# Layer-one node operations between the one-hots of the count-matrix stage, and the one-hots as two wide bf16 operations a span

## The edit

The operations on all nodes between the first layer and the count matrices go, except those on the degrees. `pair_counts` does them in blocks of four tiles (the last two blocks have three and two tiles; seven blocks in all). A block has four parts, which VectorE does after the one-hots of the spans 12k+1, 12k+4, 12k+7 and 12k+10; ScalarE takes the square roots after its copies of a span. The 32 one-hot operations of a span become two. Both take the edge places as bf16 from a copy made once (`places`), and the number row is stored with each number twice, so that two neighbouring steps lie side by side as pairs. TensorE reads one one-hot out of these pairs, with a step of two elements, and waits once a span for the one-hots, not once for every four steps.

```diff
+    PACE = bk.SPANS // NB
+    for k, blk in enumerate(blocks):
+        for j in range(4):
+            part_at[PACE * k + 3 * j + 1] = (j, blk)
-        iota = net.sb(sc, "iota_half", [P, P], BF16)
+        iota = net.sb(sc, "iota_half", [P, P, 2], BF16)
-        OHS = net.sb(sc, "onehot_src", [P, 2, SPAN, P], BF16)
-        OHD = net.sb(sc, "onehot_dst", [P, 2, SPAN, P], BF16)
+        OHS = net.sb(sc, "onehot_src", [P, 2, SPAN // 2, P, 2], BF16)
+        OHD = net.sb(sc, "onehot_dst", [P, 2, SPAN // 2, P, 2], BF16)
+        places = net.sb(sc, "local_half", [P, 2, bk.S], BF16)
+        T = net.sb(sc, "block_tmp", [P, 4, D])
...
+                dve.wait_ge(net.loaded.sem, net.loaded.after(32))
+                dve.tensor_copy(places[:, :, :], local[:, :, :]).then_inc(net.dve_done.sem, 1)
...
+                def onehot(n, k, to):
+                    of = places[:, k, n * SPAN:(n + 1) * SPAN].rearrange("p (h e) -> p h e", e=2)
+                    return dve.tensor_tensor(to, wide(iota[:, :, :], 1, SPAN // 2), wide(of, 2, P), ALU.is_equal)
+
                 def onehots(i, b, n):
                     dve.wait_ge(counted.sem, counted.after(n + 1))
-                    for e in range(SPAN):
-                        col = slice(n * SPAN + e, n * SPAN + e + 1)
-                        dve.tensor_scalar(OHS[:, b, e, :], iota[:, :], local[:, 1, col], None, ALU.is_equal)
-                        ins = dve.tensor_scalar(OHD[:, b, e, :], iota[:, :], local[:, 0, col], None, ALU.is_equal)
-                        if e % GS == GS - 1:
-                            ins.then_inc(onehot_ready.sem, 1)
-
-                spans(onehots)
+                    onehot(n, 1, OHS[:, b, :, :, :])
+                    onehot(n, 0, OHD[:, b, :, :, :]).then_inc(onehot_ready.sem, 1)
+
+                def inverse(n, a, z):
+                    root, var = st[:, 0, a:z], st[:, 1, a:z]
+                    dve.wait_ge(rooted.sem, rooted.after(n + 1))
+                    link(dve.reciprocal(root, root))
+                    link(dve.tensor_tensor(var, var, root, ALU.mult))
+                    link(dve.tensor_tensor(var, var, root, ALU.mult))
+                    link(dve.tensor_scalar(var, var, -0.5, 1.5, ALU.mult, ALU.add))
+                    link(dve.tensor_tensor(var, var, root, ALU.mult))
+
+                def nodes(j, blk):
+                    b, a, z = blk
+                    t, y, x, h = T[:, 0:z - a, :], acc[:, a:z, 0:D], X[:, a:z, :], H[:, a:z, :]
+                    row = lambda v: wide(net.vec[v], 1, z - a)
+                    dev = wide(st[:, 1, a:z], 2, D)
+                    if j == 0:
+                        link(dve.tensor_tensor(y, y, row("bias0"), ALU.add))
+                        centre_rows(dve, link, y, h, t, st[:, :, a:z])
+                        dve.sem_inc(centred.sem, 1)
+                    if j == 1:
+                        inverse(2 * b, a, z)
+                        link(dve.tensor_tensor(t, t, dev, ALU.mult))
+                        link(dve.tensor_tensor(t, t, row("gamma0"), ALU.mult))
+                        link(dve.tensor_tensor(t, t, row("beta0"), ALU.add))
+                        link(dve.scalar_tensor_tensor(out=x, in0=t, scalar=0.0, in1=x, op0=ALU.max, op1=ALU.add))
+                    if j == 2:
+                        centre_rows(dve, link, x, h, t, st[:, :, a:z])
+                        dve.sem_inc(centred.sem, 1)
+                    if j == 3:
+                        inverse(2 * b + 1, a, z)
+                        link(dve.tensor_tensor(st[:, 1, a:z], st[:, 1, a:z], roots[:, 0, a:z], ALU.mult))
+                        link(dve.scalar_tensor_tensor(out=h, in0=t, scalar=0.0, in1=dev, op0=ALU.max, op1=ALU.mult))
+
+                def onehots_and_nodes(i, b, n):
+                    onehots(i, b, n)
+                    if n in part_at:
+                        nodes(*part_at[n])
...
+                    pe.wait_ge(onehot_ready.sem, onehot_ready.after(n + 1))
                     for e in range(SPAN):
-                        if e % GS == 0:
-                            pe.wait_ge(onehot_ready.sem, onehot_ready.after(n * (SPAN // GS) + (e // GS + 1)))
-                        pe.matmul(pC[:, b, bass.ds(place[e], 1), :], OHS[:, b, e, :], OHD[:, b, e, :], start=False,
-                                  stop=False, skip_group_check=True)
+                        pe.matmul(pC[:, b, bass.ds(place[e], 1), :], OHS[:, b, e // 2, :, e % 2],
+                                  OHD[:, b, e // 2, :, e % 2], start=False, stop=False, skip_group_check=True)
...
+                def evict_and_root(i, b, n):
+                    evict(i, b, n)
+                    if n in part_at and part_at[n][0] % 2 == 0:
+                        j, (k, a, z) = part_at[n]
+                        act.wait_ge(centred.sem, centred.after(2 * k + j // 2 + 1))
+                        act.sqrt(st[:, 0, a:z], st[:, 1, a:z]).then_inc(rooted.sem, 1)
...
-            T = net.sb(sc, "node_tmp", [P, NT, D])
-            def with_bias(dve, link):
-                link(dve.tensor_tensor(acc, acc, row(net.vec["bias0"]), ALU.add))
-            by_vector(net, with_bias)
-            centre(net, acc, H, T[:, :, :], st)
-            def scale_add(dve, link):
-                t = T[:, :, :]
-                link(dve.tensor_tensor(t, t, col(st[:, 1, :]), ALU.mult))
-                link(dve.tensor_tensor(t, t, row(net.vec["gamma0"]), ALU.mult))
-                link(dve.tensor_tensor(t, t, row(net.vec["beta0"]), ALU.add))
-                link(dve.tensor_scalar(t, t, 0.0, None, ALU.max))
-                link(dve.tensor_tensor(X, X, t, ALU.add))
-            by_vector(net, scale_add)
-            norm_relu(net, X, H, T[:, :, :], st)
...
-            scale_rows(net, H, roots[:, 0, :])
```

More of the change, by code:

```diff
@@ L854, in scale_rows, with pair_counts @@
     by_vector(net, lambda dve, link: link(dve.tensor_tensor(rows, rows, wide(scale, 2, D), ALU.mult)))
-def pair_counts(net):
+def pair_counts(net, roots):
     nc, bk = net.nc, net.buckets
+    blocks = node_blocks(net)
+    NB = len(blocks)
+    X, H, acc, st = net.X, net.H, net.acc, net.st
+    PACE = bk.SPANS // NB
+    part_at = {}
+    for k, blk in enumerate(blocks):
+        for j in range(4):
+            part_at[PACE * k + 3 * j + 1] = (j, blk)
     with ExitStack() as sc:
@@ L865, in pair_counts @@
         table = net.sb(sc, "span_table_row", [1, bk.SPANS * WORDS], I32)
-        iota = net.sb(sc, "iota_half", [P, P], BF16)
+        iota = net.sb(sc, "iota_half", [P, P, 2], BF16)
         zero = net.sb(sc, "zero_half", [P, 512], BF16)
-        OHS = net.sb(sc, "onehot_src", [P, 2, SPAN, P], BF16)
-        OHD = net.sb(sc, "onehot_dst", [P, 2, SPAN, P], BF16)
+        OHS = net.sb(sc, "onehot_src", [P, 2, SPAN // 2, P, 2], BF16)
+        OHD = net.sb(sc, "onehot_dst", [P, 2, SPAN // 2, P, 2], BF16)
+        places = net.sb(sc, "local_half", [P, 2, bk.S], BF16)
         AS = net.sb(sc, "counts", [P, 2, SPAN + 1, P])
         pC = net.ps(sc, "counts_ps", [P, 2, SPAN, P])
+        T = net.sb(sc, "block_tmp", [P, 4, D])
         net.loops += 1
+        centred, rooted = net.loop_sem("centred"), net.loop_sem("rooted")
         onehot_ready, counted, evicted = (net.loop_sem(n) for n in ("onehot_ready", "counted", "evicted"))
@@ L883, in _ @@
             def _(dve):
-                dve.tensor_copy(iota[:, :], net.iota[:, :]).then_inc(net.dve_done.sem, 1)
+                dve.tensor_copy(iota[:, :, :], wide(net.iota[:, :], 2, 2)).then_inc(net.dve_done.sem, 1)
                 for b in range(2):
@@ L887, in _ @@
                 dve.memset(zero[:, :], 0.0).then_inc(net.dve_done.sem, 1)
-                dve.wait_ge(net.dve_done.sem, net.dve_done.after(4))
+                dve.wait_ge(net.loaded.sem, net.loaded.after(32))
+                dve.tensor_copy(places[:, :, :], local[:, :, :]).then_inc(net.dve_done.sem, 1)
+                dve.wait_ge(net.dve_done.sem, net.dve_done.after(5))
         net.loaded.passed(32)
-        net.dve_done.passed(4)
+        net.dve_done.passed(5)
         def spans(body):
@@ L908, in _ @@
-                spans(onehots)
+                    onehot(n, 1, OHS[:, b, :, :, :])
+                    onehot(n, 0, OHD[:, b, :, :, :]).then_inc(onehot_ready.sem, 1)
+                link = net.dve.on(dve)
+                def inverse(n, a, z):
[6 more added lines that the diff above has]
+                    link(dve.tensor_tensor(var, var, root, ALU.mult))
@@ L910, in _ @@
+                def onehots_and_nodes(i, b, n):
+                    onehots(i, b, n)
+                    if n in part_at:
+                        nodes(*part_at[n])
+                spans(onehots_and_nodes)
             @block.tensor
@@ L943, in evict @@
                     ins.then_inc(evicted.sem, 1)
-                spans(evict)
+                def evict_and_root(i, b, n):
[4 more added lines that the diff above has]
+                        act.sqrt(st[:, 0, a:z], st[:, 1, a:z]).then_inc(rooted.sem, 1)
```

(4 more changed lines are left out.)

## What the kernel has to compute

```python
h = jnp.maximum(_layernorm(x), 0.0)
# layer 0: relational attention; its end is a bias, a layernorm and a relu
out = segment_sum(msg, dst, num_segments=n_nodes) + bias
out = (out - mu) * lax.rsqrt(var + EPS) * ln_gamma + ln_beta
x = x + relu(out)
h = jnp.maximum(_layernorm(x), 0.0)
# layer 1: a sum over the edges and the node itself, scaled by degrees
xs = h * norm_in[:, None]
x = x + segment_sum(xs[s], d, num_segments=N) * norm_out[:, None]
h = jnp.maximum(_layernorm(x), 0.0)
# layer 2: out[v] = sum over edges (u, v) of e[u] / (sqrt(deg u) sqrt(deg v))
x = x + layer2(h)
# layer 3: two transformer convolutions with edge weights
x = x + layer3(jnp.maximum(_layernorm(x), 0.0))
```

## Where the time went without the edit

| what | value |
|---|---|
| median of 3 executions | 5484.96 us (5482.49 to 5486.36) |
| profiled execution, own time | 5479.65 us |
| its span | 5477.8 us |
| VectorE busy over the span | 4018.3 us, 73% |
| TensorE busy over the span | 3303.4 us, 60% |
| ScalarE busy over the span | 2062.7 us, 38% |
| granted TensorE clock, mean | 0.737 of full speed |

### Profiler output for the unedited kernel

The page is one execution under the profiler, slowest core; times in us unless marked ns, Lnnn a source line. Parts: engine busy times, 40 slices in busy tenths (PEclk is TensorE's granted clock), DMA queues, the critical chain, the costliest instruction groups (busy, mean ns, idle before and its releaser), DMA issues. The chain is left out here.

```text
span 5477.8 us, 81945 instructions
## 1 busy us (share of the span) xinstructions
PE 3303.4 (60%) x19951; PEld 2743.4 (50%) x19952; DVE 4018.3 (73%) x11972; ACT 2062.7 (38%) x5007; POOL 2480.7 (45%) x2471
## 2 busy tenths in 40 slices
PE   0784555555531783666798576666663566666662
PEld 0332545455530562444797466566652456555652
DVE  5774787777656777999435587787877577878886
ACT  0574444444420000333100255555560155555552
POOL 0002777777750000000001777777740777777750
PEclk6886566766655996888898577777776577777776
DMA  4595555555531561444675666666650566666661
GB/s 109 236 377 197 150 149 150 149 150 149 153 109 41 159 186 58 198 202 201 267 279 184 173 198 202 200 199 200 199 156 24 161 196 201 199 199 199 200 175 37
DMA packets 607881, 955.06 MB, mean 174 GB/s; under 512 B 66169, under 2 KB 403497, under 8 KB 589819
## 3 DMA queue, kind: packets, MB, share of 16 engines
q1 hardware_dynamic: 484370, 625.02, 34.2%
q0 software_dynamic: 118064, 322.86, 21.4%
q10 hardware_dynamic: 5048, 2.49, 0.2%
HBM read 576.77 MB, written 373.33 MB: 173 GB/s over the span
## 5 line engine op out<-in xcount | busy, mean ns | idle before, releaser
L1514 POOL DMA_INDIRECT k_rows<-kv_conv,src_i x1616 | 1627.9, 1007 | 2040.3 <-DVEq L2021 1548.6
L1514 POOL DMA_INDIRECT k_rows<-fused_table,pidx_i x808 | 818.0, 1012 | 283.4 <-issue 169.1
L2056 PE MATMUL pQX<-QX,onehotT 128*128 x3232 | 675.8, 373 | 438.3 <-DVE weight_terms L1918 334.3
L2056 PEld LDWEIGHTS pQX<-QX,onehotT 128*128 128x128 f32 x3232 | 586.7, 269 | 500.9 <-issue 500.1
L2071 PE MATMUL pA<-summands,onehot_sum 128*128 128x136 f32 x3040 | 609.6, 360 | 258.3 <-DVE more_sums L1954 231.1
L1686 PE MATMUL pQX<-QX,onehotT 128*128 x1616 | 446.0, 446 | 456.1 <-DVE rule_scores L1651 442.7
L2121 ACT ACTIVATE away<-iota,dloc 128x128 f32<-128x128 f32 x1616 | 516.0, 390 | 537.8 <-PE pA L2071 530.6
L2071 PEld LDWEIGHTS pA<-summands,onehot_sum 128*128 128x128 f32 x3040 | 531.5, 256 | 317.2 <-DVE summands L1962 178.7
L1917 DVE TENSOR_TENSOR products<-k_rows,pQX 128x512 f32<-128x512 f32 x404 | 275.1, 681 | 489.4 <-DMA k_rows<-kv_conv,src_i 487.5
L1686 PEld LDWEIGHTS pQX<-QX,onehotT 128*128 128x128 f32 x1616 | 370.5, 287 | 478.5 <-issue 478.5
L2144 ACT CAST onehotT<-pT 128x512 f32<-128x512 bf16 x404 | 236.7, 586 | 514.1 <-PE pT L2048 507.1
(11 more groups left out here) (502 smaller groups left out, 6300.4 us busy)
## 6 DMA issues: line engine op xcount, KB each, us to landing
second_halves<-k_rows SPq DMA_DIRECT2D x606, 256.0 KB, 2.9
v_rows_back<-second_halves SPq DMA_DIRECT2D x404, 256.0 KB, 4.1
fused_table<-fused_rows SPq DMA_DIRECT2D x200, 512.0 KB, 5.1
pair_matrices<-counts SPq DMA_DIRECT2D x88, 1024.0 KB, 3.9
pair_counts<-pair_matrices SPq DMA_DIRECT2D x50, 1600.0 KB, 6.3
rows<-second_halves SPq DMA_DIRECT2D x202, 256.0 KB, 2.8
k_rows<-kv_conv,src_i POOLq DMA_INDIRECT x1616
k_rows<-fused_table,pidx_i POOLq DMA_INDIRECT x808
```

The lines of the kernel that those rows point to most:

```text
L1514: pool.indirect_dma_start(out=slots[:, g, e, :], out_offset=None, in_=table, in_offset=bass.IndirectOffsetOnAxis(ap=indices[:, k:k + 1], a ...
L2056: ins = pe.matmul(pQX[:, e, 0:D + H], OT[:, (n - 1) % 2, e, :], net.QX[:, bass.ds(t, 1), 0:D + H], start=True, stop=True)
```

## Forecast, written ahead of the run

It took VectorE to set the count stage's pace, with TensorE and its register waits next at 4.4 us a span. 60 us of node work plus 70 us of stage made 130 us won: 5356 us, range 5312 to 5432 us.

## Measured

Faster: a run takes 1.3% less time than it did.

| | before | after |
|---|---|---|
| median, four executions each | 5483.73 us | 5411.49 us (5406.6 to 5416.0) |
| ratio to before, with 95% interval | | 0.9874 (0.9863 to 0.9886) |
| span of the profiled execution | 5477.8 us | 5414.1 us |
| last copy of layer-one sums to the first one-hot | 88.89 us | 28.27 us |
| first one-hot to the last copy of counts (both starts) | 461.7 us | 451.4 us |

The kernel is 72 us faster. The last two rows of the table are differences of start times in the two traces; they account for 60.6 and 10.3 us, while the two traced executions as a whole differ by 63.7 us, as the rest of the program took some 7 us more in the second. So most of the gain is the node work that no longer stands alone; the stage of the counts, with its one-hots cut to two operations, is hardly shorter.

A forecast was written before the change was run, and what follows sets the result against it.

The forecast's parts named there:

- The node operations that leave the path: Before the count stage: about 64 us of layer-one node work moves into it, some 3 us come back, about 60 us won.
- they need this room: VectorE in the count stage: some 75 us of moved node work in blocks fits the slack if one-hots run fast.
- The rate of the wide one-hots: VectorE, count stage: a span's one-hots take nearly 2.3 us; at the slow rate 4.5 us, giving 5435 us, chance 15%.
- The strongest case for a slower kernel: TensorE, count stage: strided one-hots double the 16 count matmuls, 6.0 us a span, 528 in all: 5495 us; slower 0.04.
- The next limit of the stage: Count stage after the cut: TensorE's work and partly overlapped register time give 4.4 us a span, 387 us, 70 less.
- TensorE's register time: Count stage: TensorE waits 1.9 us a span for registers ahead of the zero matmuls; part overlaps once one-hots are early.
- The store as a limit: Count stage: each store lands 3.9 us after its issue and waits for the one before, named as near the next limit.

## Review

### Why the gain was 72 us and not 130

**The main cause.** The change made VectorE's part of the count stage short, but TensorE's instruction queue needs nearly as long for a span as VectorE did. Each span it loads 17 place registers, 2.25 us on average, and sends out four zero matmuls, 16 register-addressed count matmuls and the one that adds the span before, 2.9 us with their address computations. That is 5.1 us against the 5.2 us that VectorE's 32 narrow one-hots took. The stage went from 461.7 to 451.4 us. With the register load done once ahead of the loop, which leaves out the places of all later spans, the changed kernel took 5344.07 us and not 5411.49, while the kernel before did not gain from the same edit (5479.56 us, ratio 1.0002). By the traces, the 72 us that were won are the 60.6 us of node operations that no longer stand alone, and some 10 us of the stage.

**The node operations that leave the path: right.** The prediction took 64 us off, gave 3 us back and so won about 60; the stretch from the last copy of the sums to the first one-hot fell from 88.89 to 28.27 us, 60.6 less. They fit in beside the wide one-hots: VectorE is busy 285 of 454 us there. That they need this room was right as well. With the blocks moved but the narrow one-hots kept, VectorE was busy 537 of 551 us and the kernel took 29 us longer than before. The blocks cost VectorE about 70 us in the changed kernel (285 less the 215 of the wide one-hots), where 75 were predicted.

**The rate of the wide one-hots: right.** Two operations of 1.22 us a span were measured, 2.4 us, where the prediction counted on nearly 2.3 and gave 15% to 4.5. The strongest case for a slower kernel, that one-hots read at a step of two elements double the time of the count matmuls, did not come: a matmul of 128x128 has a median of 229 ns with the step (first line) and 228 ns without:

```profile
L979 PE MATMUL counts_ps<-onehot_dst,onehot_src x1408: 217/229/314, 2133.5 to 2579.2; 128*128 128x128 bf16 x176
...
L926 PE MATMUL counts_ps<-onehot_dst,onehot_src x1408: 219/228/314, 2190.3 to 2646.4; 128*128 128x128 bf16 x176
```

**The next limit of the stage: wrong, and with it 60 of the 130 us.** The prediction took 4.4 us a span, since it held that part of TensorE's register time would overlap once the one-hots are early. It was 5.1 us. It had read 1.9 us of register time from TensorE's idle time ahead of the zero matmuls. That is only what showed as a gap: the load itself is 2.2 us, and the address computations and the sending of 16 matmuls, over 2 us more, run in the same queue while TensorE's array is busy with what was sent before. Array time (3.3 us a span in the changed kernel) and queue time (5.1 us) overlap; the steps within the queue do not. The kernel before had nearly the same queue: its loads took 2.19 us on average, and with the 2.9 us of the rest, as measured after, that is some 5.1 us. The two engines were nearly tied, and the trace of the kernel before said so: TensorE waited 6.3 us in all for one-hots although VectorE was busy 457 of 463 us. Its loads and these waits:

```profile
L916 PEldq TENSOR_LOAD <-span_table_row x88: 1365/2160/3055, 2186.7 to 2640.0; - x88
...
PE counts_ps L926 <- DVE onehot_dst L904: 6.3, 18, 0.7
```

A TensorE with two microseconds a span to spare would have caught up and waited, as it did for 103 us once the load was taken from the loop of the kernel before. That the measured 5411 us still lies within the forecast's 5312 to 5432 us is luck as far as the stage goes: 60 us of the forecast gain are missing for a cause that the forecast did not name.

**The store as a limit: near, but not the one that bound first.** The prediction named the chain of stores, 3.9 us from issue to landing, beside TensorE's work. With the register load out of the loop the stage ran at about 4.4 us a span, and ScalarE's copies waited 187 us for stores to land. That this is the 4.4 us of the forecast is a coincidence: the forecast had it as TensorE's 3.4 busy microseconds and a part of its register time. In the changed kernel the store acts in another way, which the prediction did not see: it lengthens the register load. With stores of 64 KB for 1,024 KB, which leaves out 15 of 16 count matrices, the load fell from 2.25 us on average to 1.37 us, and the kernel took 5328.64 us.

### What to carry to other kernels

Before an engine's work in a loop is cut, look for the engine that hardly waits for it: where the consumer's waits for the producer are near zero, the two are tied, and the cut is worth only the distance between them. Add up a loop's instruction queue by itself, with register loads and address computations that the busy time leaves out, and count it as a chain. A cut that wins little by itself (3 to 8 us for the wide one-hots alone) can still pay as room for work that stood alone elsewhere (60 us).

### What was not expected of the hardware

- A load of 17 registers from SBUF on TensorE's queue took 1.36 us with little store traffic, 80 ns a register, and up to 3.02 us while a store of 1,024 KB ran; in the changed kernel nearly every load ended within half a microsecond of a store's landing. The Trainium skill ("Runtime: NRT & Kernel Launch", "Instruction fetch mechanics") gives about 200 ns a register for TENSOR_LOAD even in bulk, speaking of the register loads that the runtime adds to a program. This kernel's own loads come out shorter: 80 ns a register undisturbed and 132 ns on average (2.25 us for 17) beside the stores.
- The two parts of the change are far from additive: the wide one-hots alone won 3 to 8 us, the node operations moved alone lost 29 us, and both together won 72 us.
